# First convolution and mixing of a strip as one group on TensorE's four column tiles, rows normalised two strips ahead

**Profile.** How to read it: one execution, slowest core, us unless ns; L and a number is a source line. 1 busy time by engine, 2 the same in 40 slices (tenths; PEclk the granted TensorE clock), 3 DMA queues, 4 the chain that set the end, 5 groups by cost and what they waited for, 6 DMA issues and landing times.

```text
span 3764.4 us, 139385 instructions
## 1 busy us (share of the span) xinstructions
PE 3590.3 (95%) x53676; PEld 2579.8 (69%) x53676; DVE 2955.3 (79%) x8233; ACT 3005.4 (80%) x6874; POOL 1372.5 (36%) x904
## 2 busy tenths in 40 slices
PE   5799999999999999999999999999999999999887
PEld 4567777767777677777767777676777767777554
DVE  5478888788887888878788787888878788776776
ACT  3588888888888888888888888888888888888774
POOL 1033333333333333333333333333333333333434
PEclk9999999999999999999999999999999999999989
DMA  7788988888888897988889888898888889788654
GB/s 228 207 221 220 260 219 240 244 228 247 230 247 230 245 246 217 256 222 245 238 233 253 220 248 230 238 252 216 254 226 243 241 232 253 197 225 217 182 154 121
DMA packets 797826, 858.73 MB, mean 228 GB/s; under 512 B 63590, under 2 KB 661300, under 8 KB 797172
## 3 DMA queue, kind: packets, MB, share of 16 engines
q1 hardware_dynamic: 797172, 849.82, 82.3%
HBM read 576.81 MB, written 272.76 MB: 226 GB/s over the span
## 4 chain that ended last, share of the span: by engine, by line
PE 84%; ACT 9%; issue 3%; DVE 1%; POOL 1%; DMA 1%; SPq 0%; POOLq 0%; ACTq 0%; DVEq 0%
PE bank L783 36%; PE bank L724 11%; PE bank L745 10%; PE bank L709 8%; PE bank L765 4%; PE bank L733 3%; PE bank L732 3%; PE bank L760 3%; ACT arena L962 2%; PE bank L716 2%; PE bank L762 1%; PE bank L717 1%; PE bank L734 1%; POOL arena L1100 1%; ACT L983 1%
## 5 line engine op out<-in xcount | busy, mean ns | idle before, releaser
L783 PE MATMUL bank<-tb,u 96*32 96x256 f32 x27648 | 1610.4, 382 | 20.1 <-DVE arena L1325 19.8
L1100 POOL TENSOR_TENSOR arena<-arena 32x512 f32<-32x512 f32 x512 | 654.4, 1278 | 2334.1 <-ACT arena L964 2320.8
L783 PEld LDWEIGHTS bank<-tb,u 96*32 96x32 f32 x27648 | 856.4, 109 | 617.9 <-issue 88.2
L1003 ACT ACTIVATE dr<-bank,b0c 32x128 f32<-32x128 f32 x1024 | 367.3, 359 | 436.8 <-PE bank L745 425.6
L1343 DVE SCALAR_TENSOR_TENSOR arena<-dr 96x256 f32<-96x256 f32 x513 | 380.1, 741 | 365.2 <-ACT dr L983 359.2
L745 PE MATMUL bank<-arena,cur_w 128*32 128x128 f32 x12288 | 446.1, 278 | 97.1 <-ACT arena L953 87.6
L724 PE MATMUL bank<-gmat,tsb 128*128 128x256 f32 x2048 | 532.3, 383 | 2.4 <-ACT arena L992 1.1
L962 ACT ACTIVATE arena<-bank 32x384 f32<-32x384 f32 x1024 | 491.8, 480 | 40.3 <-PE bank L765 12.0
L745 PEld LDWEIGHTS bank<-arena,cur_w 128*32 128x32 f32 x12288 | 332.8, 110 | 252.3 <-ACT arena L953 195.8
L1367 DVE COPY arena<-bank 128x256 f32<-128x256 f32 x512 | 217.5, 425 | 331.8 <-PE bank L734 325.7
L1072 POOL TENSOR_TENSOR arena<-arena 128x1024 f32<-128x1024 f32 (+1 forms) x193 | 457.7, 2371 | 15.1
(11 more groups left out here) (156 smaller groups left out, 5964.4 us busy)
## 6 DMA issues: line engine op xcount, KB each, us to landing
planes<-arena SPq DMA_DIRECT2D x512, 320.0 KB, 4.4
arena<-planes SPq DMA_DIRECT2D x256, 384.0 KB
stat_raw<-in_x SPq DMA_DIRECT2D x182, 512.0 KB, 5.9
arena<-in_x SPq DMA_DIRECT2D x704, 128.0 KB, 4.6
arena<-in_x SPq DMA_DIRECT2D x176, 384.0 KB, 4.9
out<-arena SPq DMA_DIRECT2D x176, 384.0 KB, 4.3
arena<-in_x SPq DMA_DIRECT2D x256, 256.0 KB, 3.8
arena<-planes SPq DMA_DIRECT2D x256, 256.0 KB
```

Source lines behind the costliest of these rows:

```text
L783: last = mm(bank[j * G:(j + 1) * G, w * 2 * N:(w + 1) * 2 * N], u2[:, m, dw, third * G:(third + 1) * G], tb[:, g % 2, m, 2 * quarter:2 * q ...
L1003: op = act.activation(dr[0:G, k * ROWS + r, :], ps_c0[p, 0:N], ACT.Identity, bias=b0c[0:G, 0:1])
L1100: pool.tensor_tensor(sq[G:2 * G, 0, :], sq[G:2 * G, 0, :], sq[G:2 * G, 1, :], ALU.add).then_inc(sum_sb, 1)
```

**Starting point.**

| | before |
|---|---|
| median of 3 runs | 3760.36 us (3759.28 to 3769.89) |
| the profiled execution's own time | 3766.43 us |
| its span in the trace | 3764.4 us |
| TensorE matmul busy | 3590.3 us, 95% |
| TensorE weight load busy | 2579.8 us, 69% |
| VectorE busy | 2955.3 us, 79% |
| ScalarE busy | 3005.4 us, 80% |
| GpSimd busy | 1372.5 us, 36% |
| weight loads of the first convolution (L745) that waited for ScalarE's L953 | 335 times |
| the DMA queue of the data, share of 16 engines | 82.3% |

**Computes.**

```python
x_0, x_05, x_1 = (x[:, :C0], x[:, C0:C - C0], x[:, C - C0:])          # C0 = 32
x_0 = _group_conv(x_0, conv0_w[None] * Y0[..., None, None], conv0_b, 1)      # 3x3, gated weights
Fre = _frft2d(x_05, _frft_mat(H, alpha), _frft_mat(W, alpha))
Mix = _group_conv(concat(Fre.real, Fre.imag), conv05_w * Y, conv05_b, 0)     # 1x1, 64 -> 64
IFRFT = jnp.abs(_frft2d(Mix as complex, back)) / (H * W)
mix = _group_conv(concat(rfft2(x_1).real, .imag), conv1_w * Y1, conv1_b, 0)  # 1x1, 64 -> 64
x_1 = jnp.fft.irfft2(mix as complex)
out = conv2(concat([x_0, IFRFT, x_1]))                                       # 3x3, 96 -> 96
```

**Patch.** The two functions of the convolution and the mixing become one. Tiles 0 and 1 of the array hold the even and the odd rows of the strip's convolution, each matmul with two rows (256 columns) in place of one; tile 3 does the whole FFT mixing (512 columns), tile 2 half of the fractional mixing (512 columns), and the other half of it goes to tiles 2 and 3 of the convolution's bank, 256 columns each. All waits stand ahead of the group. `x0` has two buffers, ScalarE normalises strip t + 2 in step t, and the raw rows of a strip are loaded two steps earlier. The evictions are cut to fit: one instruction for two rows. At the start, all pieces for the first statistics have a buffer of their own and are loaded at once.

```diff
-        first_raw = [carve(2 * PIECE) for _ in range(PIECES // 2 - 3)]
-        first_raw += [stat_raw[0][:, :], stat_raw[1][:, :], first_raw[0]]
+        first_raw = [carve(2 * PIECE) for _ in range(PIECES // 2 - 2)]
+        first_raw += [stat_raw[0][:, :], stat_raw[1][:, :]]
...
-        x0 = carve(2, N + 2)
+        x0 = [carve(2, N + 2) for _ in range(2)]
...
-            for t in range(PIECES // 2 - 1):
+            for t in range(PIECES // 2):
                 load_stats(0, t, t % 2, first_raw[t], start_in[t // 2])
...
-            for dst, src, loaded in small[:len(small) // 2]:
-                sp.dma_start(dst, src).then_inc(loaded, 16)
-            sp.wait_ge(piece_sb, 2)
-            load_stats(0, PIECES // 2 - 1, 1, first_raw[PIECES // 2 - 1], start_in[PIECES // 4 - 1])
-            for dst, src, loaded in small[len(small) // 2:]:
+            for dst, src, loaded in small:
                 sp.dma_start(dst, src).then_inc(loaded, 16)
...
+            def load_mixed(u):
+                n, s, _, k = place(u)
+                slot = k // 2
                 if u >= 4:
                     sp.wait_ge(mix_ps, done(u - 3))
                 sp.dma_start(mixin[slot][0:G], x_mix[n, :, :, bass.ds(s * PX, 2 * PX)])\
...
-                if t == -2:
+                if t == -4:
                     sp.wait_ge(credited, 1)
+                if k % 2 == 0 and 0 <= t + 4 < STEPS:
+                    load_pixels(t + 4)
                 if strip_loads:
-                    load_pixels(u)
+                    load_mixed(u)
                     if u % S:
                         load_planes(u)
...
-            def first_conv(n, s):
-                b = n * S + s
-                if is_strip(s, 0):
+            def first_conv_and_mixes(n, s, g, k):
+                b, slot, here = n * S + s, slot_of(k), x0[(n * S + s) % 2]
+                px = slice(k % 2 * PX, (k % 2 + 1) * PX)
+                if s == 0:
                     pe.wait_ge(back_sb, done(n))
                 pe.wait_ge(x0_sb, done(b))
-                pe.wait_ge(c0_sb, before(b))
-                pe.wait_ge(c0a_sb, before(b))
-                for dw in range(3):
-                    for r in range(ROWS):
-                        last = mm(ps_c0[r * G:(r + 1) * G, 0:N], cur_w0[n % 2][:, dw, r % 2, :],
-                                  x0[:, r // 2, dw:dw + N], start=(dw == 0), stop=(dw == 2))
-                last.then_inc(c0_ps, 1)
-
-            def mixes(n, s, g, k):
-                b, first, slot = n * S + s, is_strip(s, 0), slot_of(k)
                 pe.wait_ge(mix_in[slot], uses(n, g) * 16)
                 pe.wait_ge(planes_in[slot], uses(n, g) * 48)
-                pe.wait_ge(sq_sb, before(b))
-                pe.wait_ge(fft_sb, before(b))
-                three = slice(k % 2 * PX, k % 2 * PX + 3 * N)
-                fourth = slice(k % 2 * PX + 3 * N, (k % 2 + 1) * PX)
-                mm(ps_mix[2 * G:3 * G, 0:3 * N], cur_fft[n % 2][:, :], mixin[slot][:, 1, three],
-                   start=True, stop=not first)
-                for part in range(2):
-                    mm(ps_mix[part * G:(part + 1) * G, 0:3 * N], cur_freq[n % 2][0:C + NP, part * G:(part + 1) * G],
-                       mixin[slot][0:C + NP, 0, three], start=True, stop=True)
-                mm(ps_mix[3 * G:4 * G, 2 * N:3 * N], cur_fft[n % 2][:, :], mixin[slot][:, 1, fourth],
+                for evicted in (c0_sb, c0a_sb, sq_sb, fft_sb):
+                    pe.wait_ge(evicted, before(b))
+
+                def conv_tap(dw):
+                    for odd in range(2):
+                        last = mm(ps_c0[odd * G:(odd + 1) * G, 0:2 * N], cur_w0[n % 2][:, dw, odd, :],
+                                  here[:, :, dw:dw + N], start=(dw == 0), stop=(dw == 2))
+                    return last
+
+                conv_tap(0)
+                mm(ps_mix[2 * G:3 * G, :], cur_freq[n % 2][0:C + NP, 0:G], mixin[slot][0:C + NP, 0, px],
                    start=True, stop=True)
-                for part in range(2):
-                    last = mm(ps_mix[3 * G:4 * G, part * N:(part + 1) * N],
-                              cur_freq[n % 2][0:C + NP, part * G:(part + 1) * G],
-                              mixin[slot][0:C + NP, 0, fourth], start=True, stop=True)
-                if first:
-                    last = mm(ps_mix[2 * G:3 * G, 0:N], b1rows[:, :], row0[:, :],
+                mm(ps_mix[3 * G:4 * G, :], cur_fft[n % 2][:, :], mixin[slot][:, 1, px],
+                   start=True, stop=(s > 0))
+                conv_tap(1)
+                conv_tap(2).then_inc(c0_ps, 1)
+                for half in range(2):
+                    part = slice(px.start + half * 2 * N, px.start + (half + 1) * 2 * N)
+                    last = mm(ps_c0[(2 + half) * G:(3 + half) * G, 0:2 * N], cur_freq[n % 2][0:C + NP, G:2 * G],
+                              mixin[slot][0:C + NP, 0, part], start=True, stop=True)
+                if s == 0:
+                    last = mm(ps_mix[3 * G:4 * G, 0:N], b1rows[:, :], row0[:, :],
                               start=False, stop=True)
                 last.then_inc(mix_ps, 1)
...
                 act.wait_ge(x0_in[slot_of(k)], uses(n, g) * 64)
-                act.wait_ge(c0_ps, before(b))
+                if b >= 2:
+                    act.wait_ge(c0_ps, done(b - 2))
...
-                for part in range(2):
-                    act.activation(sq[G:2 * G, part, 0:3 * N], ps_mix[part * G:(part + 1) * G, 0:3 * N],
-                                   ACT.Square)
-                act.activation(sq[G:2 * G, :, 3 * N:4 * N],
-                               ps_mix[3 * G:4 * G, 0:2 * N].rearrange("p (a b) -> p a b", a=2),
-                               ACT.Square).then_inc(sq_sb, 1)
+                act.activation(sq[G:2 * G, 0, :], ps_mix[2 * G:3 * G, :], ACT.Square)
+                for half in range(2):
+                    op = act.activation(sq[G:2 * G, 1, half * 2 * N:(half + 1) * 2 * N],
+                                        ps_c0[(2 + half) * G:(3 + half) * G, 0:2 * N], ACT.Square)
+                op.then_inc(sq_sb, 1)
...
-                act.activation(dr[2 * G:3 * G, k * ROWS:k * ROWS + 3, :], strip(ps_mix[2 * G:3 * G, 0:3 * N]),
-                               ACT.Identity, bias=cur_bf[n % 2][2 * G:3 * G, 0:1])
-                act.activation(dr[2 * G:3 * G, k * ROWS + 3, :], ps_mix[3 * G:4 * G, 2 * N:3 * N],
+                act.activation(dr[2 * G:3 * G, k * ROWS:(k + 1) * ROWS, :], strip(ps_mix[3 * G:4 * G, :]),
                                ACT.Identity, bias=cur_bf[n % 2][2 * G:3 * G, 0:1]).then_inc(fft_sb, 1)
...
-                for r in range(2):
-                    p = slice(r * G, (r + 1) * G)
-                    op = act.activation(dr[0:G, k * ROWS + r, :], ps_c0[p, 0:N], ACT.Identity,
-                                        bias=b0c[0:G, 0:1])
-                op.then_inc(c0a_sb, 1)
+                act.activation(dr[0:G, k * ROWS:(k + 1) * ROWS:2, :], strip(ps_c0[0:G, 0:2 * N]), ACT.Identity,
+                               bias=b0c[0:G, 0:1]).then_inc(c0a_sb, 1)
...
-                if -1 <= t < STEPS - 1:
-                    normalise(*place(t + 1))
+                if -2 <= t < STEPS - 2:
+                    normalise(*place(t + 2))
...
-                    for r in range(2, ROWS):
-                        p = slice(r * G, (r + 1) * G)
-                        op = ts(dr[0:G, k * ROWS + r, :], ps_c0[p, 0:N], b0c[p, 0:1], None, ALU.add)
-                    op.then_inc(c0_sb, 1)
+                    ts(dr[0:G, k * ROWS + 1:(k + 1) * ROWS:2, :], strip(ps_c0[G:2 * G, 0:2 * N]),
+                       b0c[G:2 * G, 0:1], None, ALU.add).then_inc(c0_sb, 1)
```

More of the change, by code:

```diff
@@ L199, in build @@
         pimg = sb("pimg", [N, 4, N])
-        arena = sb("arena", [N, 18980])
+        arena = sb("arena", [N, 19240])
         at = [0]
@@ L207, in carve @@
             at[0] += size
-            assert at[0] <= 18980
+            assert at[0] <= 19240
             names = " ".join("abc"[:len(dims)])
@@ L858, in step @@
                 if t >= 0:
-                    first_conv(n, s)
-                    mixes(n, s, g, k)
+                    first_conv_and_mixes(n, s, g, k)
                 elif tout is not None:
@@ L948, in normalise @@
                         v = 1 if s == 0 and p == 0 else 2 if s == S - 1 and p == 1 else 0
-                        op = act.activation(x0[:, p, 1:N + 1], src[:, p, :],
+                        op = act.activation(x0[b % 2][:, p, 1:N + 1], src[:, p, :],
                                             ACT.Identity, bias=cur_rb[n % 2][:, v, 1:2],
@@ L952, in normalise @@
                 else:
-                    op = act.activation(x0[:, :, 1:N + 1], src, ACT.Identity,
+                    op = act.activation(x0[b % 2][:, :, 1:N + 1], src, ACT.Identity,
                                         bias=cur_rb[n % 2][:, 0, 1:2], scale=cur_rb[n % 2][:, 0, 0:1])
@@ L1026, in step @@
                     magnitudes(t, k)
```

(11 more changed lines are left out.)

**Estimate beforehand.** The prediction took TensorE, busy 95% of the span, as the bound. From 3760 us it took 94 + 30 = 124 us of waits and gaps and added 20 us given back: 3656, predicted as 3655 us, range 3610 to 3720.

**Outcome.** Change in run time: -3.0%.

| | before | after |
|---|---|---|
| median | 3761.57 us (3759.28 to 3769.89, 4 runs) | 3650.97 us (3648.84 to 3653.52, 4 runs) |
| ratio after to before | | 0.9702 (95% interval 0.9686 to 0.9719) |
| profiled execution, span | 3764.4 us | 3650.2 us |

A forecast was written before the change was run, and what follows sets the result against it.

The forecast's parts named there:

- The long waits: First convolution waiting for ScalarE's normalised rows: 61 waits of 87.6 us, 16 of 6.4 us; 94 us counted as removable.
- The short gaps: Convolution's passes held up by a weight load waiting for the normalise: 274 times 0.11 us gives 30 us.
- The failed step: Two buffers and a normalise two strips ahead let ScalarE, at 80%, catch up; nearly all of 124 us removed.
- The regrouping: Convolution and mixing as one group: worth little, 1536 columns per tile as before, 1.3 to 1.4 us after 1.31.
- shorter evictions: ScalarE saves two evictions per strip, some 0.4 us, but the first one comes free later.
- The price: 20 us given back: TensorE's waits ahead of the group, longer L783 waits on VectorE (19.8 us), DMA queue at 82%.
- The strongest way to end slower: Tiles don't fill each other's gaps, group takes 1.7 us for 1.31: 200 us lost, about 3835 us; slower 0.07.

The follow-up runs named there:

- the distance alone: Kernel before with two buffers for the normalised rows, the normalise two strips ahead, raw rows loaded two steps earlier; 3734.71 us, ratio 0.9926.
- the group with its evictions: Kernel after with one buffer for normalised rows, the normalise one strip ahead, row loads and loads at the start as before; 3731.90 us, ratio 0.9919.

**Why the prediction was right, and which step of it failed.**

The main cause of the 110.6 us is that TensorE no longer waits for the last instruction of ScalarE's step, and that ScalarE and VectorE are then quick enough to make up a delay before the second convolution feels it. With the old matmuls, the normalise two strips ahead and ScalarE relieved of 0.74 us a strip the kernel took 3655.14 us beside 3766.73 us, the whole effect.

- The long waits. The prediction counted 94 us of waits for the normalise as removed, and took them for one kind. In the list of waits they fell to 14.1 us, but what that was worth differs by place. The largest part, 44.3 us, stood ahead of strips 25 and 26 of images 0 to 13 and came from ScalarE's function tables, which the prediction doesn't name: four loads of 1.28 us an image. With sigmoid and sine left out the old kernel took 64.5 us less and the new one only 3.5 us less. Strips 24 to 26 gave 68.3 us, more than the waits, as TensorE's clock fell behind the longer of them: the strip behind a wait of 1.97 us ran at a mean granted clock of 0.80, and after the change at 1.00 (strip 26 is 14.0 us shorter over all images). In the first image 19.2 us of such waits went, and it became 29.1 us shorter, 3.6 of them in strips 24 to 26. In the last image they fell from 23.2 to 14.1 us and nothing was won, as TensorE waits longer for VectorE there: from its first strip to the end of the span 241.4 us became 243.1.
- The short gaps. It took 0.11 us for each of 274 strips, 30 us. With the distance alone a usual strip with two product units fell from 6.42 to 6.31 us, just 0.11 us, so the size was right. The count was not: the 335 waits of the table before are 274 of weight loads and 61 of matmuls, and each of the 61 long ones has one of the 274 ahead of it, so 213 strips had a short gap alone, 23 us. In images 1 to 13, outside strips 24 to 26, 28 and 29, the distance alone won 21.2 us.
- The failed step is "ScalarE's 80% leaves it time to catch up, so I count nearly all of 94 + 30 = 124 us as removed", with 20 us against it for all new waits. As the regrouping was called worth little, the distance alone had to bring this, and it gained 27.6 us. ScalarE did catch up, within three strips. VectorE, which had waited 2.33 us for ScalarE's square roots and has its own stages for the next images there, did not: its first instruction on the convolution's rows came 6.63 us behind the group's start in strip 27 (median of images 1 to 13), where 5.23 us are measured in the changed kernel. So its instructions ran into GpSimd's sums in strip 28, and it was 8.26 us behind (3.45 in the changed kernel). The second convolution waited for it 75.1 us in all where it had been 19.8, 40.6 of them in strip 28. The strips with the table loads became 4.5 us an image shorter, and strips 28 and 29 grew by 4.9 us. A mean of 80% says nothing of a stretch in which table loads and the stages for the next images stand close together, nor of the engine that waits for it.
- The regrouping. The prediction called it worth little and its shorter evictions a small thing (0.4 us of ScalarE a strip; from the first eviction to the last before the transforms it was 3.08 us in a strip of the trace and became 2.44 us, 0.64 us less). For the matmuls this held: with the distance in both, a usual strip takes 6.31 us with the old matmuls and 6.29 with the new, about 10 us in 512 strips. For the evictions it didn't: they are what keeps the 4.9 us an image from being given back. With the distance and 0.74 us of ScalarE's evictions left out the kernel was 111.6 us faster than the kernel before in the same runs, with the distance and one of VectorE's left out 96.4 us, with the distance alone 27.6 us.
- The price. 20 us were put on new waits. The wait of the second convolution for VectorE grew by 17.0 us, from 19.8 to 36.8 (33 us of it in the last image), the wait for the planes' transfers by 5.8 us, and the first group starts 5.0 us later than before, at 148.2 us of the span, as all waits of mixing now stand ahead of it (before, its mixing alone came late, at 149.9 us). Against this stand gains that the prediction didn't have: the clock, and the part of the first image beyond its waits. Strips 1 to 7 of that image took 6.4 to 8.8 us and now take 4.4 to 6.5 us, and with the distance alone they took 5.3 to 5.9 us.

So the total of 3655 us was met within 4 us partly by luck: the clock and the first image gave more than was counted, the last image and the short gaps less, and shorter evictions, counted at nothing, made up for a distance that alone would have brought a quarter. The strongest way to end slower, tiles that hold each other back, did not show: the group's median went from 1.45 to 1.41 us.

What stays open: the two shortened lists were tested by leaving out somewhat more than the change saves (0.74 for 0.64 us of ScalarE, some 0.36 for 0.24 us of VectorE), so how much of the change's own effect each carries isn't measured. That the table loads start VectorE's delay is read from the traces (without them, in the kernel before, it is never more than 3.60 us behind in strips 24 to 28); the distance alone without table loads was not run, nor a kernel in which GpSimd's sums stand elsewhere. The earlier loads at the start were never run by themselves.

**What to carry to other kernels.**

Where one engine's last instruction of a step feeds the other's first, a wait per step says less than the spread: look for the few steps in which the feeding engine has an extra (here 1.28 us table loads), and give the hand-over a buffer more. Then follow the delay on: a buffer moves a late engine's debt to the next engine in the chain, and it is only gone if that chain has slack within the next few steps, so shorten the lists of the late engines together with adding the distance. Test the parts alone: here the distance gave 27.6 us and the group with its evictions 30.4 us, and together 110.6.

**What the runs showed of the hardware that was not expected.**

- A wait of 1.97 us on TensorE was followed by 3.2 us at a mean granted clock of 0.58; a wait of 1.19 us one strip earlier was not (1.00 in the 4.8 us from 2130.20 to 2135.00), nor one of 1.35 us in the kernel with the new matmuls and evictions but the old normalise (1.00 over the strip behind it).
- VectorE's instructions of 0.28 us took 1.37 and 2.43 us while GpSimd added two tiles in SBUF, and ended 0.15 us after it. So VectorE's busy time isn't its work alone: with the old matmuls and the normalise two strips ahead it was 2946.0 us, and with two of ScalarE's evictions left out as well 3021.2 us, for the same VectorE instructions. Of these 75 us, 62 are in one instruction with two inputs in SBUF, with a mean of 0.74 us and then 0.86 us; 265 of the 513 took over 0.5 us, and these end 0.28 or 0.29 us after an instruction of GpSimd.
